# Second attention of a fused graph network: the bf16 parts of each head on GpSimd

## The chip, the cores and the metric

One NeuronCore of a Trainium2 chip runs the whole kernel in one launch. The metric is the device time in microseconds, lower being better. TensorE multiplies matrices, VectorE and ScalarE do elementwise work, GpSimd (POOL in the profile) does elementwise work and issues some DMAs, SyncE issues the others.

## What is computed

Four layers over a graph of 2048 nodes with 512 features, each behind a layer norm and a relu and added to its input. Layers 0 and 3 are graph attentions. The change is in the attention of layer 3, with 8 heads of 64 columns:

```python
Wh = jnp.einsum('nf,hfd->hnd', x, W)
e_src = jnp.einsum('hnd,hd->hn', Wh, a1)
e_dst = jnp.einsum('hnd,hd->hn', Wh, a2)
e = jax.nn.leaky_relu(e_src[:, :, None] + e_dst[:, None, :], ALPHA)
e = jnp.where(adj[None] > 0, e, NEG)
att = jax.nn.softmax(e, axis=-1)
h = jnp.einsum('hnm,hmd->hnd', att, Wh)
```

An exponential of a leaky relu of a sum of two scores is one of two products of exponentials, by the sign of the sum. So the kernel makes 0/1 masks (neighbours with a positive sum, and the other neighbours), and TensorE multiplies them with values that are weighted once with exp(s2) and once with exp(0.2 s2). To keep near f32 precision with bf16 operands, each weighted value is split in three bf16 parts, whose sums are added at the end.

## The kernel before, in words

`build_attention` (line 516) serves both attentions. For layer 3 it is called with 8 heads, `terms` = 3, `separate` = True and `direct` = []. Then a head has NU = 2 units g of UW = 1024 rows, G = 16 units in all; a unit has two halves c of 512 rows (IT = 4 tiles of 128), and the 2048 neighbours are NB = 4 blocks b of JB = 4 tiles j.

- SyncE loads the row of first scores for each g, broadcast to all partitions (`s1_wide`, two buffers).
- ScalarE, `steps(g, b)` (line 591): four activations L601 of 128x1024 write the steps of a block into the mask ring. From g = 2 on it waits until TensorE has used this block of unit g-2 in its second half.
- VectorE, `make_masks(g, b)` (line 658): L666 ands the steps with the adjacency, L669 makes the other mask; both are int32 operations of 128x1024 on SBUF. Masks have two buffers, by g.
- The parts of a head: `weigh` (L678, VectorE) makes `weighted`, 128x2080 f32, from `values` and `exp_s2`; `hi_part` (L611, ScalarE) rounds it to bf16 into `parts`; `rest_part` (L683, VectorE) subtracts this; `mid_part` (L616, ScalarE) rounds the rest; `lo_part` (L689, VectorE) subtracts that into the third part and raises `parts_ready`. In the order of the engines they stand between the mask blocks of the head's first unit; for head 0 `weigh` comes ahead of all. `parts` has two buffers, by head, `weighted` has one.
- TensorE (line 759) loops over pairs of heads. For each g and c it waits for `sums_out` at 2g+c+1, which says that the PSUM sums of the same half of unit g-1 have been read, at the start of a head for `parts_ready`, and in the first half for each block's masks. 128 matmuls (L781 and L788 in turn) make a half; `masks_used` rises by one per block.
- VectorE, `rows_out(q)` (line 699), for half q = 2g+c: two reductions L709 read the three terms of the sums from PSUM (and raise `sums_out`), L717, L720, L723 and L725 scale, add, divide and write the head's result.

The order on VectorE is written out by hand (lines 732 to 756): for unit g the masks of blocks 0 and 1, `rows_out(2(g-2)+1)`, the masks of blocks 2 and 3, `rows_out(2(g-1))`. GpSimd has nothing in this stage but a semaphore increment (line 587).

Of the kernel before, what the change touches and what calls it, by code (L numbers as in the profile page):

```python
# [40 lines left out]
ALU = mybir.AluOpType  # L41
# [3 lines left out]
P = 128  # L45
# [470 lines left out]
def build_attention(nc, name, settle, heads, keep, adj8, s1_dram, ring, terms, separate, direct):  # L516
# [14 lines left out]
    with ExitStack() as stack:  # L531
# [40 lines left out]
        with nc.Block() as block:  # L572
# [11 lines left out]

            @block.gpsimd
            def _(pool):
                settle(pool)

            @block.scalar
            def _(act):  # L590
                def steps(g, b):
                    if b == 0:
                        act.wait_ge(s1_loaded[g % 2], 16 * (g // 2 + 1))
                    if g >= 2:

                        act.wait_ge(masks_used, NB * (2 * (g - 2) + 1) + b + 1)
                    for j in range(b * JB, (b + 1) * JB):
                        if j in direct:
                            continue

                        op = nc.scalar.activation(mask[g % 2][:, j, :].bitcast(F8), s1_wide[g % 2][:], ACT.Relu,  # L601
                                                  bias=step_bias[:, j, g // NU:g // NU + 1], scale=STEP_SCALE,
                                                  saturate=False)
                    op.then_inc(steps_ready, 1)

                def hi_part(head):

                    act.wait_ge(weighted_ready, head + 1)
                    if head >= 2:
                        act.wait_ge(masks_used, NB * 2 * NU * (head - 1))  # L610
                    nc.scalar.mul(part(head, 0), weighted[:],  # L611
                                  1.0 if terms == 3 else 1.0 / LO_SCALE).then_inc(hi_ready, 1)

                def mid_part(head):
                    act.wait_ge(rest_ready, head + 1)
                    nc.scalar.copy(part(head, 1), weighted[:]).then_inc(mid_ready, 1)  # L616

                def low_sums(q):

                    act.wait_ge(masks_used, NB * (q + 1))  # L620
                    act.wait_ge(sums_out, q + 2)
                    nc.scalar.mul(low[:], by_term(q)[:, :, :, 1, :], 1.0 / LO_SCALE).then_inc(low_out, 1)

                for g in range(G):
                    head = g // NU
                    for b in range(NB):
                        steps(g, b)
                        if terms == 2:
                            if b == 1 and g >= 2:
                                low_sums(2 * (g - 2) + 1)  # L630
                            if b == (3 if g else 0):
                                hi_part(head)
                            if b == 3 and g >= 1:
                                low_sums(2 * (g - 1))
                        elif g % NU == 0:
                            if b == (1 if g else 0):
                                hi_part(head)
                            if b == (2 if g else 1):
                                mid_part(head)
                if terms == 2:  # L640
                    low_sums(2 * (G - 2) + 1)
                    low_sums(2 * (G - 1))
                    low_sums(2 * (G - 1) + 1)

            @block.vector
            def _(dve):
# [31 lines left out]
                    nc.vector.tensor_tensor(weighted[:].rearrange("p (j s) c -> p j s c", s=2), v_rows, exps,  # L678
                                            ALU.mult).then_inc(weighted_ready, 1)

                def rest_part(head):
                    dve.wait_ge(hi_ready, head + 1)
                    nc.vector.tensor_tensor(weighted[:], weighted[:], part(head, 0),  # L683
                                            ALU.subtract).then_inc(rest_ready, 1)

                def lo_part(head):
                    if terms == 3:
                        dve.wait_ge(mid_ready, head + 1)
                        nc.vector.tensor_tensor(part(head, 2), weighted[:], part(head, 1),  # L689
                                                ALU.subtract).then_inc(parts_ready, 1)  # L690
                        return
                    dve.wait_ge(hi_ready, head + 1)
                    nc.vector.scalar_tensor_tensor(out=part(head, 1), in0=part(head, 0), scalar=-LO_SCALE,
                                                   in1=weighted[:], op0=ALU.mult, op1=ALU.add).then_inc(lo_ready, 1)
# [31 lines left out]
                                            recip[:].broadcast_to([P, IT, dh]), ALU.mult).then_inc(row_step, 1)  # L726

                dve.sem_inc(sums_out, 2)
                weigh(0)
                if direct:  # L730
                    direct_masks(0, 0)
                for g in range(G):
                    head, first = g // NU, g % NU == 0
                    for b in range(NB):
                        if direct and NB * g + b + 1 < NB * G:
                            direct_masks((NB * g + b + 1) // NB, (b + 1) % NB)
# [5 lines left out]
                        if terms == 2:  # L742
                            if b == 1 and g:
                                weigh(head)
                            if b == (3 if g else 0):
                                lo_part(head)
                        elif first:
                            if b == 0 and g:
                                weigh(head)
                            if b == (1 if g else 0):  # L750
                                rest_part(head)
                            if b == (2 if g else 1):
                                lo_part(head)
                rows_out(2 * (G - 2) + 1)
                rows_out(2 * (G - 1))
# [991 lines left out]
```

## Time and profile before

| | us |
|---|---|
| median of 3 runs | 1703.85 (1703.72 to 1708.27) |
| the profiled execution, its own time | 1704.42 |
| its span on the core | 1702.8 |
| TensorE matmuls busy | 1472.8 (86%) |
| VectorE busy | 1055.4 (62%) |
| ScalarE busy | 884.4 (52%) |
| GpSimd busy | 253.3 (15%) |
| TensorE's granted clock, mean | 0.939 of full speed |

Times inside the span are microseconds from its start. The second attention lies between about 1202 and 1600 us. Engines are PE (TensorE), DVE (VectorE), ACT (ScalarE) and POOL (GpSimd); L666 is line 666 of the kernel. What stands in brackets behind an instruction is how long its engine sat idle before it and what released it. Busy matmuls overlap each other, so their pitch (start to start) is what counts, and spans of GpSimd are rough.

### The profile page before, as it was taken

Reading aid. Unit: us, or ns where it says so; the run is one execution under the profiler, and the core shown is the slowest. Engines: PE = TensorE matmul, PEld = TensorE weight load, DVE = VectorE, ACT = ScalarE, POOL = GpSimd, SP = SyncE. Lnnn points to the kernel's source line nnn. Section 1 sums busy time; section 2 is a strip of 40 time slices with the busy share of each in tenths; the row PEclk is TensorE's granted clock in tenths of the full one; section 3 lists DMA queues with packets and bytes.
Section 4 is the critical chain, followed back from the end, with each engine's and each line's share of the span. In section 5 each row is a group of like instructions: output and inputs, shape, how many; then the busy total and the mean of one; then the engine's idle time right before and its main releaser. Section 6 shows DMA issues by size and latency. Waiting matters only on the chain. (4 is left out here: it accounts for less than half of the span.)

```text
span 1702.8 us, 37180 instructions
## 1 busy us (share of the span) xinstructions
PE 1472.8 (86%) x15478; PEld 1119.1 (66%) x15478; DVE 1055.4 (62%) x1491; ACT 884.4 (52%) x913; POOL 253.3 (15%) x330
## 2 busy tenths in 40 slices
PE   6976699998999685999659989989489999999698
PEld 3636699998999332444324434445389999999586
DVE  4356988888984474656442242233588788877473
ACT  2309998988982372111141110022698787876053
POOL 3620000000000132333220000058100000000023
PEclk9997899999999897999969989999699999999899
DMA  8501110110100324344310022200100000000123
GB/s 161 74 13 69 52 53 28 53 53 28 53 28 3 99 101 147 127 147 147 134 52 0 1 74 74 81 7 0 40 26 26 14 26 27 26 27 2 63 75 99
DMA packets 35636, 98.30 MB, mean 58 GB/s; under 512 B 3936, under 2 KB 4832, under 8 KB 31328
## 3 DMA queue, kind: packets, MB, share of 16 engines
q1 hardware_dynamic: 29776, 70.66, 12.5%
q0 software_dynamic: 5696, 25.17, 5.9%
q8 instruction: 137, 2.24, 0.6%
q14 instruction: 27, 0.22, 0.0%
HBM read 91.23 MB, written 17.17 MB: 64 GB/s over the span
## 5 line engine op out<-in xcount | busy, mean ns | idle before, releaser
L781 PE MATMUL att_ps_sums<-att_parts,all_ring 128*128 128x132 f16 (+1 forms) x6144 | 737.4, 233 | 90.1 <-issue 34.2
L601 ACT ACTIVATE all_ring<-att_s_wide,keep_step_bias 128x1024 fp8e4<-128x1024 f32 (+1 forms) x432 | 604.6, 1484 | 89.6 <-PE att_ps_sums L788 52.0
L781 PEld LDWEIGHTS att_ps_sums<-att_parts,all_ring 128*128 128x128 fp8e4 x6144 | 574.9, 99 | 93.3 <-issue 92.6
L788 PE MATMUL att_ps_sums<-att_minus,all_adj 128*128 128x66 f16 x4096 | 374.8, 195 | 0.0
L788 PEld LDWEIGHTS att_ps_sums<-att_minus,all_adj 128*128 128x128 fp8e4 x4096 | 368.3, 99 | 0.0
L788 PE MATMUL att_ps_sums<-att_parts,all_ring 128*128 128x195 bf16 x2048 | 362.2, 251 | 0.0
L666 DVE TENSOR_TENSOR all_ring<-all_ring,all_adj 128x2048 int32<-128x2048 int32 (+1 forms) x128 | 224.3, 1753 | 61.2 <-ACT all_ring L601 59.9
L788 PEld LDWEIGHTS att_ps_sums<-att_parts,all_ring 128*128 128x128 fp8e4 x2048 | 202.0, 99 | 0.7
L1093 PE MATMUL norm_prod_hi<-all_ring,all_values_or_sym 128*128 128x512 f16 x256 | 98.7, 385 | 34.1 <-PEq L1281 34.1
L653 DVE TENSOR_SCALAR all_ring<-att_s_wide,keep_neg_s 128x2048 uint8<-128x2048 f32 x80 | 101.0, 1280 | 38.8 <-PE att_ps_sums L788 35.5
L1093 PE MATMUL lin_prod_hi<-all_ring,all_adj 128*128 128x512 f16 x256 | 97.9, 382 | 20.7 <-DMA lin_bias<-in_b 20.7
L1093 PE MATMUL second_prod_hi<-all_ring,all_adj 128*128 128x512 f16 x256 | 99.5, 389 | 8.2 <-DVE second_y L1110 4.1
L1093 PE MATMUL second_prod_lo<-all_ring,all_adj 128*128 128x512 f16 x256 | 99.4, 388 | 0.0
L1093 PE MATMUL norm_prod_lo<-all_ring,all_values_or_sym 128*128 128x512 f16 x256 | 98.5, 385 | 0.0
L1093 PE MATMUL lin_prod_lo<-all_ring,all_adj 128*128 128x512 f16 x256 | 97.8, 382 | 0.0
L1503 POOL TENSOR_TENSOR mlp_xb<-mlp_x,mlp_b 128x512 f32<-128x512 f32 x16 | 22.3, 1394 | 463.9 <-DMA mlp_x<-after_l 410.1
L186 ACT ACTIVATE proj_h<-all_ring,proj_ln_shift,proj_ln_rstd 128x512 f32 (+1 forms) x32 | 26.0, 814 | 118.3 <-POOL proj_ln_shift L180 117.8
L169 POOL TENSOR_TENSOR out_ln_rstd<-out_ln_var_eps,all_neg_half 128x1 f32<-128x1 f32 x16 | 8.8, 549 | 514.0 <-DVE out_ln_neg_mean L163 514.0
L376 DVE COPY all_values_or_sym<-proj_ps_v 128x512 f32 (+1 forms) x32 | 22.1, 692 | 95.6 <-PE proj_ps_s L439 95.6
L669 DVE TENSOR_TENSOR all_ring<-all_adj,all_ring 128x1024 int32<-128x1024 int32 x64 | 78.4, 1225 | 2.2
L709 DVE TENSOR_REDUCE att_sums<-att_ps_sums 128x260 f32<-128x780 f32 x64 | 58.9, 961 | 31.6 <-PE att_ps_sums L788 31.6
L1093 PEld LDWEIGHTS norm_prod_hi<-all_ring,all_values_or_sym 128*128 128x128 fp8e4 x256 | 25.4, 99 | 66.1 <-issue 36.8
(167 smaller groups left out, 1920.9 us busy)
## 6 DMA issues: line engine op xcount, KB each, us to landing
att_s_wide<-s_rows SPq DMA_DIRECT2D x16, 1024.0 KB, 4.7
lin_adj_rows<-in_adj POOLq DMA_DIRECT2D x16, 1024.0 KB, 5.1
att_s_wide<-s_rows SPq DMA_DIRECT2D x16, 512.0 KB, 3.7
all_ring<-in_x SPq DMA_DIRECT2D x16, 256.0 KB, 7.5
all_adj<-in_adj_t POOLq DMA_DIRECT2D x4, 1024.0 KB, 32.8
out_x<-in_x SPq DMA_DIRECT2D x16, 256.0 KB, 2.8
after_l<-out_x SPq DMA_DIRECT2D x16, 256.0 KB, 2.7
lin_x<-after_l SPq DMA_DIRECT2D x16, 256.0 KB, 2.9
```

The source lines that it names most:

```text
L169: nc.gpsimd.tensor_tensor(self.rstd[par][:], self.var_eps[par][:], self.consts["neg_half"][:, 0:1], ALU.pow).then_inc(self.rstd_done, 1)
L186: return self.nc.scalar.activation(out, x, ACT.Relu, bias=self.shift[par][:], scale=scale[par][:])
L376: nc.vector.tensor_copy(values[:, t, :, 0:dh], ps_v[par][:].rearrange("p (h d) -> p h d", h=heads))
L601: op = nc.scalar.activation(mask[g % 2][:, j, :].bitcast(F8), s1_wide[g % 2][:], ACT.Relu, bias=step_bias[:, j, g // NU:g // NU + 1], scal ...
L653: op = nc.vector.tensor_scalar(mask[g % 2][:, j, :], s1_wide[g % 2][:], keep["neg_s2"][:, j, g // NU:g // NU + 1], ONE_F8, ALU.is_gt, ALU. ...
L666: nc.vector.tensor_tensor(made, made, near, ALU.bitwise_and).then_inc(mask_made, 1)
L669: nc.vector.tensor_tensor(words(other[g % 2][:, js, :]), near, made, ALU.bitwise_xor).then_inc(other_made, 1)
L709: op = nc.vector.tensor_reduce(sums[:, :, s, :], by_term(q)[:, :, s].rearrange("p i n c -> p i c n"), AX_X, ALU.add)
L781: nc.tensor.matmul(out[:, 0:width], mask[p][:, j, near].bitcast(F8), parts[u][:, j, 0:width], start=(opens_bank and q == 0), stop=(j == T ...
L788: mm = nc.tensor.matmul(out[:, side:2 * side], rest_of, b_terms, start=False, stop=(j == T - 1), skip_group_check=True)
L1093: mm = self.nc.tensor.matmul(out[par][:], self.matrix[:, j, t * P:(t + 1) * P], self.parts[:, j, n, :], start=(j == 0), stop=(j == T - 1))
L1503: nc.gpsimd.tensor_tensor(xb[par][:], x[par][:], b4[:], ALU.add).then_inc(xb_ready, 1)
```

## The change

In the attention with three terms, VectorE and ScalarE no longer make the parts. GpSimd runs `make_parts(head)` for all heads in order. For head 2 and later it first waits until TensorE has used up head-2. It then makes five passes of 128x2080, all with two operands: `values` times `exp_s2` into `weighted` and once more into the first part in bf16; `weighted` minus the first part into the second part (bf16) and then in place; `weighted` minus the second part into the third. What was a rounding copy is now the rounding of an arithmetic result as it is written. The attention with two terms keeps its code.

```diff
             @block.gpsimd
             def _(pool):
+                def make_parts(head):
+
+                    if head >= 2:
+                        pool.wait_ge(masks_used, NB * 2 * NU * (head - 1))
+                    if head:
+                        pool.wait_ge(parts_ready, head)
+                    v_rows = values[:, :, head:head + 1, :].broadcast_to([P, T, 2, c1])
+                    exps = exp_s2[:, :, head, :].unsqueeze(3).broadcast_to([P, T, 2, c1])
+                    whole = weighted[:].rearrange("p (j s) c -> p j s c", s=2)
+                    first = part(head, 0).rearrange("p (j s) c -> p j s c", s=2)
+                    nc.gpsimd.tensor_tensor(whole, v_rows, exps, ALU.mult)
+                    nc.gpsimd.tensor_tensor(first, v_rows, exps, ALU.mult).then_inc(hi_ready, 1)
+                    pool.wait_ge(hi_ready, head + 1)
+                    nc.gpsimd.tensor_tensor(part(head, 1), weighted[:], part(head, 0),
+                                            ALU.subtract).then_inc(mid_ready, 1)
+                    pool.wait_ge(mid_ready, head + 1)
+                    nc.gpsimd.tensor_tensor(weighted[:], weighted[:], part(head, 0),
+                                            ALU.subtract).then_inc(rest_ready, 1)
+                    pool.wait_ge(rest_ready, head + 1)
+                    nc.gpsimd.tensor_tensor(part(head, 2), weighted[:], part(head, 1),
+                                            ALU.subtract).then_inc(parts_ready, 1)
+
                 settle(pool)
+                if terms == 3:
+                    for head in range(heads):
+                        make_parts(head)
...
-                    nc.scalar.mul(part(head, 0), weighted[:],
-                                  1.0 if terms == 3 else 1.0 / LO_SCALE).then_inc(hi_ready, 1)
-
-                def mid_part(head):
-                    act.wait_ge(rest_ready, head + 1)
-                    nc.scalar.copy(part(head, 1), weighted[:]).then_inc(mid_ready, 1)
+                    nc.scalar.mul(part(head, 0), weighted[:], 1.0 / LO_SCALE).then_inc(hi_ready, 1)
...
-                        elif g % NU == 0:
-                            if b == (1 if g else 0):
-                                hi_part(head)
-                            if b == (2 if g else 1):
-                                mid_part(head)
...
-                def rest_part(head):
-                    dve.wait_ge(hi_ready, head + 1)
-                    nc.vector.tensor_tensor(weighted[:], weighted[:], part(head, 0),
-                                            ALU.subtract).then_inc(rest_ready, 1)
-
                 def lo_part(head):
-                    if terms == 3:
-                        dve.wait_ge(mid_ready, head + 1)
-                        nc.vector.tensor_tensor(part(head, 2), weighted[:], part(head, 1),
-                                                ALU.subtract).then_inc(parts_ready, 1)
-                        return
...
-                weigh(0)
+                if terms == 2:
+                    weigh(0)
...
-                        elif first:
-                            if b == 0 and g:
-                                weigh(head)
-                            if b == (1 if g else 0):
-                                rest_part(head)
-                            if b == (2 if g else 1):
-                                lo_part(head)
```

## Rows read from the trace of the kernel before

**Rows 1.** Stretch of the stage: us, busy us (x count) of PE, PEld, DVE, ACT, POOL, clock, DMA.
```profile
1400.00:1500.00 100.00, 97.75 (x1114) 97.29 (x1112) 83.69 (x91) 82.14 (x77) 0.00 (x0) 0.98 0.07 26
```
**Rows 2.** Groups by line and form, 1202 to 1600 us: busy us, mean ns | idle before.
```profile
L601 ACT ACTIVATE all_ring<-att_s_wide,keep_step_bias 128x1024 fp8e4<-128x1024 f32 x256 | 268.4, 1134 | 46.4 <-PE att_ps_sums L788 38.1 <-DMA att_s_wide<-s_rows 8.3
...
L666 DVE TENSOR_TENSOR all_ring<-all_ring,all_adj 128x1024 int32<-128x1024 int32 x64 | 78.2, 1221 | 47.7 <-ACT all_ring L601 46.6
L709 DVE TENSOR_REDUCE att_sums<-att_ps_sums 128x260 f32<-128x780 f32 x64 | 58.9, 961 | 31.6 <-PE att_ps_sums L788 31.6
L678 DVE TENSOR_TENSOR att_weighted<-all_values_or_sym,keep_exp_s 128x2080 f32<-128x2080 f32 x8 | 18.6, 2319 | 0.8 <-PEq L293 0.8
```
**Rows 3.** TensorE in time: start, us, instruction [idle before <-releaser].
```profile
1221.75 0.32 PE L781 MATMUL att_ps_sums<-att_parts,all_ring 128*128 128x195 bf16 x1 [20.56 <-DVE att_parts L689]
...
1248.06 0.24 PE L781 MATMUL att_ps_sums<-att_parts,all_ring 128*128 128x195 bf16 x1 [2.06 <-DVE att_sums L709]
...
1270.08 0.25 PE L788 MATMUL att_ps_sums<-att_parts,all_ring 128*128 128x195 bf16 x1
...
1272.79 0.24 PE L781 MATMUL att_ps_sums<-att_parts,all_ring 128*128 128x195 bf16 x1 [2.46 <-DVE att_sums L709]
...
1506.41 0.32 PE L781 MATMUL att_ps_sums<-att_parts,all_ring 128*128 128x195 bf16 x1 [2.52 <-issue]
...
1509.30 0.25 PE L781 MATMUL att_ps_sums<-att_parts,all_ring 128*128 128x195 bf16 x1
```
**Rows 4.** VectorE in time, a mask block, a `rows_out` and the next block.
```profile
1505.09 1.22 DVE L666 TENSOR_TENSOR all_ring<-all_ring,all_adj 128x1024 int32<-128x1024 int32 x1
...
1507.49 1.84 DVE L709 TENSOR_REDUCE att_sums<-att_ps_sums 128x260 f32<-128x780 f32 x2
...
1510.85 1.22 DVE L666 TENSOR_TENSOR all_ring<-all_ring,all_adj 128x1024 int32<-128x1024 int32 x1
```
**Rows 5.** GpSimd by line: ns min/median/max, first and last start (L180 by group).
```profile
L322 POOL TENSOR_TENSOR all_ring<-all_ring x32: 1262/1267/1395, 27.9 to 1198.1; 128x512 f32<-128x512 f32 x32
...
L319 POOL TENSOR_TENSOR all_ring<-all_values_or_sym x32: 1034/1040/1151, 26.8 to 1197.0; 128x512 f32 x20, 128x512 f32<-128x512 f32 x12
...
L927 POOL TENSOR_TENSOR out_split_rest<-out_h,all_ring x16: 1149/1158/1417, 585.4 to 653.2; 128x512 f32<-128x512 f32 x16
...
L180 POOL TENSOR_TENSOR proj_ln_shift<-proj_ln_neg_mean,proj_ln_rstd 128x1 f32<-128x1 f32 x32 | 6.1, 189 | 2.5
```
**Rows 6.** Meetings of GpSimd and VectorE in time, and L1594 by line.
```profile
686.00 2.29 DVE L1247 SCALAR_TENSOR_TENSOR all_values_or_sym<-lin_adj_rows,all_values_or_sym 128x2048 fp8e4<-128x2048 f32 x1
686.56 1.78 POOL L176 TENSOR_TENSOR all_ln_scale<-lin_ln_rstd,all_dinv 128x1 f32<-128x1 f32 x1 [0.18 <-POOL lin_ln_rstd L169]
...
1640.00 1.43 POOL L1503 TENSOR_TENSOR mlp_xb<-mlp_x,mlp_b 128x512 f32<-128x512 f32 x1 [2.99 <-DVE mlp_y L1615]
1640.58 1.40 DVE L1594 SCALAR_TENSOR_TENSOR mlp_mixed<-all_values_or_sym,all_has_neighbour,mlp_lonely_mean 128x512 f32<-128x512 f32 x1 [0.28 <-DVE mlp_lonely_mean L1590]
...
L1594 DVE SCALAR_TENSOR_TENSOR mlp_mixed<-all_values_or_sym,all_has_neighbour,mlp_lonely_mean x16: 750/1400/1520, 1604.1 to 1669.6; 128x512 f32<-128x512 f32 x16
```
**Rows 7.** Both engines in time at the end of the projection.
```profile
1196.99 1.04 POOL L319 TENSOR_TENSOR all_ring<-all_values_or_sym 128x512 f32<-128x512 f32 x1 [0.73 <-DVE proj_s L381]
...
1197.15 1.23 DVE L397 SCALAR_TENSOR_TENSOR all_ring<-proj_s 128x128 f32<-128x128 f32 x2
...
1198.11 1.40 POOL L322 TENSOR_TENSOR all_ring<-all_ring 128x512 f32<-128x512 f32 x1
...
1199.46 1.28 POOL L328 TENSOR_TENSOR all_value_sum<-all_value_sum,all_values_or_sym 128x520 f32<-128x520 f32 x1
1199.54 0.69 DVE L404 TENSOR_REDUCE proj_largest<-all_ring 128x1 f32<-128x512 f32 x1 [0.70 <-POOL all_ring L322]
```
**Rows 8.** VectorE in time at the start of the stage.
```profile
1202.52 2.33 DVE L678 TENSOR_TENSOR att_weighted<-all_values_or_sym,keep_exp_s 128x2080 f32<-128x2080 f32 x1 [0.84 <-PEq L293]
1210.78 1.23 DVE L666 TENSOR_TENSOR all_ring<-all_ring,all_adj 128x1024 int32<-128x1024 int32 x1 [5.93 <-ACT all_ring L601]
```

More of the change, by code:

```diff
@@ L732, in _ @@
                 for g in range(G):
-                    head, first = g // NU, g % NU == 0
+                    head = g // NU
                     for b in range(NB):
```

## The prediction

> **What bounds the kernel now.** I read the views in this order. First the busy time by stretch of the second attention: between 1400 and 1500 us TensorE's matmuls fill 97.75 of 100 us, VectorE 83.69, ScalarE 82.14 and GpSimd nothing [rows 1]. So this stage is bound by TensorE, with VectorE some 16% from being full, and an idle engine is offered the work. Then the groups by line: a mask block costs VectorE two operations of 1.22 us (L666; L669 is alike), each preparation pass over 128x2080 costs it 2.32 us (L678; L683 and L689 are alike), ScalarE needs 1.13 us for each of four steps of a block, at most 4.5 us, and the two reductions of a `rows_out` take 0.96 us each [rows 2]. Then the matmuls in time. The stage's first matmul starts at 1221.75, after 20.56 us of waiting for the last part of head 0 (L689). One work unit g (two half-passes c, 256 matmuls) runs from 1248.06 to 1270.08, one pitch of 0.09 more being its end: 22.1 us for g, 11.05 for a half-pass, 44.2 for a head. Head 1 starts at 1272.79. At the edge of TensorE's loop, once in two heads, there is a wait of its own: 2.52 us of idle before 1506.41, or 2.8 from the last start, and until 1509.30 the matmuls start at the slower pitch of 0.16 us, which costs 18 x 0.077 = 1.4 us more [rows 3]. There are three such edges, ahead of heads 2, 4 and 6.
>
> Last, the order on VectorE, in the stretch where g has four blocks: a block (L666, L669) starts 2.40 us before the reductions that follow it, and a whole `rows_out` (L709 to L725) takes 3.36 us, of which 1.87 are reductions and 1.49 the three small operations and the reciprocal [rows 4].
>
> **What TensorE asks for.** A half-pass c of g may start when the reductions of the same c of g-1 are done (`sums_out`), and c = 0 of g also needs the mask blocks of g. VectorE does blocks 0 and 1 of g, the rows of (g-2, c = 1), blocks 2 and 3, the rows of (g-1, c = 0). So if a head starts on TensorE at time 0 with unit g, VectorE is then about to do block 1 of g+1, and must be through with [block 1, rows, blocks 2 and 3, reductions] by 22.1 us, when TensorE wants (g+1, c = 0). Its own work there is 2.5 + 1.9 + 1.5 + 2.5 + 2.5 + 1.9 = 12.8 us. That is the 9 us of slack on which the change lives.
>
> **The change, removed.** Per head VectorE loses 3 x 2.32 = 7.0 us and ScalarE 3.9 us of passes. Neither engine sets the pace once the first head runs, so I count nothing for it, except that two waits of TensorE in head 0 (2.3 and 2.7 us before 1248.06 and 1272.79) lie inside the start-up sum below.
>
> **Added on GpSimd: five passes over 128x2080 per head.** Its rows [rows 5]: an addition of 128x512 f32 takes 1267 ns, a multiplication whose two operands are the same tensor 1040, a subtraction with an f16 operand 1158, and a one-element multiplication 0.19 us, which I take as the fixed part. Per element that is (1267-189)/511 = 2.11 ns, 1.67 and 1.90. For 2080 elements: 4.58, 3.65 and 4.13 us. The three subtractions read f32 and bf16, nearest to the 1158 row: 3 x 4.13 = 12.4. The two multiplications read two different f32 tensors (with stride-0 axes, which no row shows). I take 4.58, the row with two f32 operands, and keep 3.65 as the lower end. A head then costs 9.2 + 12.4 = 21.6 us (19.7 to 22.9, the latter with all five at 4.58), and 0.3 for four handovers to itself of 0.08. On an engine of its own this would hide well: a chain starts when TensorE has finished head h-2, and has 44 us.
>
> **But GpSimd and VectorE exclude one another.** A one-element GpSimd multiplication (L176), 0.19 us elsewhere, takes 1.78 us when it meets a VectorE operation with two SBUF operands (L1247): it starts at 686.56 and ends with it, at 688.3. The other way, L1594 on VectorE starts at 1640.58 in the middle of a GpSimd addition (1640.00 to 1641.43) and takes 1.40 us; its shortest instance is 0.75 [rows 6]. At the end of the projection the two alternate: L397 (two operations in 1.23 us) is held until L319 ends at 1198.03, its second one then slips in, and GpSimd's next addition grows to 1.40. A VectorE reduction beside GpSimd's 1.28 us addition keeps its 0.69 us [rows 7]. So two-operand operations are serial with GpSimd's, each pass as a whole, and reductions are not. The Trainium skill (page "SBUF — State Buffer", section "Who interferes with whom") states it as an exclusive lock on the shared port pair: a VectorE instruction with two SBUF inputs and a GpSimd instruction that reads SBUF block each other fully, whichever came first. By that rule, as by the rows, the stage slows down; if the lock did not hold for these operations the result would be the third case below.
>
> L666, L669, L717, L720 and L725 all have two SBUF operands.
>
> **Sum for a middle head (1, 3, 5).** At time 0 GpSimd starts the parts of the next head but one. VectorE's 12.8 us becomes 12.8 - 1.9 (the first reductions run beside a GpSimd pass) + 21.6 + 0.3 = 32.8 us, whatever the order of turns, if GpSimd gets a turn between any two operations. TensorE wants the result at 22.1: it waits 10.7 us, then pays 1.4 for the slower pitch after an idle time [rows 3]: 12.1. The rest of the head has no GpSimd work: VectorE needs 8.4 us per half-pass of 11.05 and is back in its place by the next head. For heads 2, 4 and 6 the loop edge (2.8 + 1.4 us) is already paid after time 0, so TensorE asks at 26.3: 6.5 + 1.4 = 7.9. Chains for heads 2 to 7 run in heads 1 to 6: 3 x 12.1 + 3 x 7.9 = 60 us. Head 7 has none.
>
> **Sum for the start.** Parts of heads 0 and 1 are made one after the other from 1202.5, where VectorE starts its first pass now; the masks of g = 0 cannot start before 1210.8 [rows 8]. With alternate turns the ten passes lie around the eight mask operations of g = 0: 1202.5 + 2 x 21.6 + 8 x 1.23 + 0.8 = 1256.3 until its last block. TensorE has then only that block of the first half-pass left: 2.8 + 1.4 us, a second half-pass of 11.05, and g = 1 of 22.1 (whose masks are ready at about 1256.3 + 10), so head 1 starts at 1293.6 in place of 1272.8: 20.8 us later. The parts themselves would be ready at about 1229; it is the masks that are late.
>
> Total: 1704.4 (this execution's own time, 1702.8 of span and 1.6 around it; the median of the runs is 1703.85, so the same within 0.6) + 60 + 20.8 = **1785 us**. With multiplications at 3.65 it is 6 x 1.9 + 3.7 = 15 less, 1770; with all five at 4.58 it is 11 more, 1796.
>
> **The rivals.** (a) GpSimd gets a turn only where VectorE reduces or idles. Then three passes (13.3 us) fall before the decisive reductions: 10.9 + 13.3 = 24.2, a wait of 2.1; the last two (8.3) hit the next half-pass, 24.2 + 8.4 + 8.3 - 1.9 = 39.0 against 35.3, a wait of 3.7. Middle heads lose 5.8, those after a loop edge 1.6; six heads 22, the start about as above: 1747. Rows 7 speak against it, since GpSimd's addition came right behind a VectorE operation that another followed.
> (b) The other side, no slowdown: the wide mask operations don't exclude GpSimd, or only for a fraction of a pass. It decides at 9 us of blocking per head in the 22 us window; below that TensorE sees none. Then only the first parts are late, 1202.5 + 21.9 = 1224.4 against 1221.6, +2.9, and the two waits in head 0 go, -5.0: 1702. For it: the wide int32 operations of L666 and L669 are other forms than L1247 and L1594, which collided. Against it: both directions are in the rows.
> (c) The stride-0 operands make the two multiplications twice as dear: 9.2 us more per chain, 6 x 9.2 + 18 = +73, 1858. No row shows such operands.
> That the change does not do what it says can hardly be: the old calls are gone and TensorE's condition is the new count.
>
> **Chances and range.** The forecast with its price bounds 0.72, (a) 0.17, (b) 0.06, (c) 0.05. The range 1740 to 1805 takes in the price bounds (1770 to 1796), 9 us above for handovers that I have not counted, and most of (a); (b) and (c) stay out. A difference under 0.3% (5 us) is about what a measurement of this kernel cannot tell from none: faster 0.02, within 0.3% 0.04, slower 0.94, the first two from (b).
>
> **What would show it.** Right: L666 and L669 with means well over 1.22 us and single ones near 5.8 (a pass and itself); L717 to L725 alike; L709 unchanged at 0.96; GpSimd passes stretched by at most about 1.2 us; one TensorE wait of 6 to 11 us in the middle of each of heads 1 to 6, ended by L709 or L669, and none in head 7; a first g broken in pieces, its masks done near 1256. Wrong: masks at 1.22 us beside a running GpSimd pass (b); two small waits per head in place of one (a); TensorE waiting for the parts of heads 1 to 7, which would mean that the passes are far dearer than the rows say (c).

## The result and the profile after

The changed kernel takes 1759.09 us (median of 4 runs, 1756.99 to 1762.48) against 1706.06 beside it: ratio 1.0308, interval 1.0275 to 1.0341. It is 53 us slower, inside the range on record (1740 to 1805) and 26 us under the forecast of 1785.

TensorE's waits in the second attention of the changed kernel (engine, line and tile, what it waited for, us in total, times, the longest):

```profile
PE att_ps_sums L780 <- DVE att_sums L714: 29.9, 9, 6.1
PE att_ps_sums L780 <- POOL att_parts L606: 22.8, 1, 22.8
PE att_ps_sums L780 <- DVE all_ring L684: 12.3, 3, 6.6
PE att_ps_sums L780 <- issue: 6.9, 3, 2.4
```

Before, the wait for the first parts was 20.56 us and the reductions (L709, now L714) cost 2.1 and 2.5 us in head 0 [rows 3]. Now the reductions cost 29.9 us and in head 0 masks (L684) cost 12.3. After head 0 TensorE never waits for parts. The groups of VectorE and GpSimd, changed kernel, same columns as [rows 2] and [rows 5]:

```profile
L684 DVE TENSOR_TENSOR all_ring<-all_adj,all_ring 128x1024 int32<-128x1024 int32 x64 | 113.1, 1767 | 2.2
L681 DVE TENSOR_TENSOR all_ring<-all_ring,all_adj 128x1024 int32<-128x1024 int32 x64 | 112.3, 1755 | 40.2 <-ACT all_ring L626 40.0
L714 DVE TENSOR_REDUCE att_sums<-att_ps_sums 128x260 f32<-128x780 f32 x64 | 58.9, 960 | 22.9 <-PE att_ps_sums L787 22.8
L600 POOL TENSOR_TENSOR att_parts<-att_weighted,att_parts 128x2080 bf16<-128x2080 f32 x8 | 37.9, 4735 | 0.6
L725 DVE TENSOR_TENSOR att_sums<-att_sums 128x260 f32<-128x260 f32 x32 | 35.7, 1115 | 1.1
```

The mask operation L681 (L666 before, 1221 ns) now has a mean of 1755 ns, with the same operands. L725 (L720 before, 0.43 us) has 1115. The reductions, which read PSUM, kept 960 ns. How this comes about shows in head 1 of the changed kernel, both engines in time (start, us, instruction):

```profile
1296.10 3.70 POOL L597 TENSOR_TENSOR att_weighted<-all_values_or_sym,keep_exp_s 128x2080 f32<-128x2080 f32 x1 [40.01 <-PE att_ps_sums L787]
1299.76 4.68 POOL L598 TENSOR_TENSOR att_parts<-all_values_or_sym,keep_exp_s 128x2080 bf16<-128x2080 f32 x1
1304.52 4.84 POOL L600 TENSOR_TENSOR att_parts<-att_weighted,att_parts 128x2080 bf16<-128x2080 f32 x1
1309.44 4.04 POOL L603 TENSOR_TENSOR att_weighted<-att_weighted,att_parts 128x2080 f32<-128x2080 f32 x1
1313.56 4.05 POOL L606 TENSOR_TENSOR att_parts<-att_weighted,att_parts 128x2080 bf16<-128x2080 f32 x1
```

```profile
1296.29 4.60 DVE L681 TENSOR_TENSOR all_ring<-all_ring,all_adj 128x1024 int32<-128x1024 int32 x1 [1.68 <-ACT all_ring L626]
1300.92 4.60 DVE L684 TENSOR_TENSOR all_ring<-all_adj,all_ring 128x1024 int32<-128x1024 int32 x1
1305.45 1.83 DVE L714 TENSOR_REDUCE att_sums<-att_ps_sums 128x260 f32<-128x780 f32 x2
1307.31 2.33 DVE L722 TENSOR_TENSOR att_sums<-att_sums,keep_row_factor 128x260 f32<-128x260 f32 x1
1309.68 4.09 DVE L725 TENSOR_TENSOR att_sums<-att_sums 128x260 f32<-128x260 f32 x1
...
1314.02 3.88 DVE L730 TENSOR_TENSOR all_values_or_sym<-att_sums,att_recip 128x256 f32<-128x256 f32 x1
1317.82 1.21 DVE L681 TENSOR_TENSOR all_ring<-all_ring,all_adj 128x1024 int32<-128x1024 int32 x1
...
1322.61 1.84 DVE L714 TENSOR_REDUCE att_sums<-att_ps_sums 128x260 f32<-128x780 f32 x2
```

Each of VectorE's two-operand operations ends just behind the end of a GpSimd pass: the masks, of 1.22 us themselves, 1.1 us behind it (1300.89 against 1299.80), the small operations, of 0.43, 0.3 us behind it (1309.64 against 1309.36). The reductions at 1305.45 run beside a pass untouched. Five turns later VectorE is free again, at 1317.8, and the reductions that TensorE needs end at 1324.45. TensorE in time, changed kernel:

```profile
1307.42 0.24 PE L780 MATMUL att_ps_sums<-att_parts,all_ring 128*128 128x195 bf16 x1 [0.35 <-DVE att_sums L714]
...
1324.69 0.32 PE L780 MATMUL att_ps_sums<-att_parts,all_ring 128*128 128x195 bf16 x1 [6.05 <-DVE att_sums L714]
...
1377.13 0.24 PE L780 MATMUL att_ps_sums<-att_parts,all_ring 128*128 128x195 bf16 x1 [2.43 <-DVE att_sums L714]
...
1428.12 0.32 PE L780 MATMUL att_ps_sums<-att_parts,all_ring 128*128 128x195 bf16 x1 [6.05 <-DVE att_sums L714]
```

Heads 1, 3 and 5 each have a wait of 0.35 or 0.40 and one of 6.05 us, heads 2, 4 and 6 (behind a loop edge) one of 2.43, 3.96 and 4.25, head 7 none.

Where the time went: head 1 starts 70.3 us into the stage before (1202.52 to 1272.79) and 85.2 us after (1210.77 to 1296.0), so the start costs 14.9 us. From there to the last matmul it is 323.3 us before (to 1596.09) and 359.2 after (to 1655.18), so the heads cost 35.9. Together 50.8. The profiled executions differ by 58.1 (1762.48 against 1704.42); the rest lies ahead of the stage, in code that is the same in both. Other kernels below with that same code reached the stage anywhere between these two, and one and the same kernel at 1209.6 us in one execution and at 1205.7 in another (aligned and aligned_again).

### The profile page after: what moved, and what is told of

It reads as the page before. It is cut to its first block and busy times, and to the rows that moved or that the text cites. A ratio compares the mean times of both kernels' runs of the same rounds, so it can differ in the third digit from the quotient of the medians.

```text
span 1760.9 us, 37180 instructions
## 1 busy us (share of the span) xinstructions
PE 1491.0 (85%) x15478; PEld 1132.6 (64%) x15478; DVE 1123.5 (64%) x1467; ACT 854.1 (49%) x897; POOL 426.4 (24%) x370
## 5 line engine op out<-in xcount | busy, mean ns | idle before, releaser
L780 PE MATMUL att_ps_sums<-att_parts,all_ring 128*128 128x132 f16 (+1 forms) x6144 | 753.3, 235 | 132.0 <-issue 35.5
L780 PEld LDWEIGHTS att_ps_sums<-att_parts,all_ring 128*128 128x128 fp8e4 x6144 | 582.8, 100 | 138.5 <-issue 136.9
L787 PE MATMUL att_ps_sums<-att_minus,all_adj 128*128 128x66 f16 x4096 | 380.4, 197 | 0.0
L787 PE MATMUL att_ps_sums<-att_parts,all_ring 128*128 128x195 bf16 x2048 | 372.4, 255 | 0.0
L681 DVE TENSOR_TENSOR all_ring<-all_ring,all_adj 128x2048 int32<-128x2048 int32 (+1 forms) x128 | 258.5, 2020 | 53.8 <-ACT all_ring L626 53.5
L787 PEld LDWEIGHTS att_ps_sums<-att_parts,all_ring 128*128 128x128 fp8e4 x2048 | 204.9, 100 | 1.4
L1092 PE MATMUL lin_prod_hi<-all_ring,all_adj 128*128 128x512 f16 x256 | 98.3, 384 | 20.6 <-DMA lin_bias<-in_b 20.6
L684 DVE TENSOR_TENSOR all_ring<-all_adj,all_ring 128x1024 int32<-128x1024 int32 x64 | 113.1, 1767 | 2.2
L597 POOL TENSOR_TENSOR att_weighted<-all_values_or_sym,keep_exp_s 128x2080 f32<-128x2080 f32 x8 | 30.6, 3819 | 196.9 <-PE att_ps_sums L787 195.1
L714 DVE TENSOR_REDUCE att_sums<-att_ps_sums 128x260 f32<-128x780 f32 x64 | 58.9, 960 | 22.9 <-PE att_ps_sums L787 22.8
L1092 PEld LDWEIGHTS norm_prod_hi<-all_ring,all_values_or_sym 128*128 128x128 fp8e4 x256 | 25.2, 98 | 65.5 <-issue 35.9
```

The source lines that it names most:

```text
L597: nc.gpsimd.tensor_tensor(whole, v_rows, exps, ALU.mult)
L681: nc.vector.tensor_tensor(made, made, near, ALU.bitwise_and).then_inc(mask_made, 1)
L684: nc.vector.tensor_tensor(words(other[g % 2][:, js, :]), near, made, ALU.bitwise_xor).then_inc(other_made, 1)
L714: op = nc.vector.tensor_reduce(sums[:, :, s, :], by_term(q)[:, :, s].rearrange("p i n c -> p i c n"), AX_X, ALU.add)
L780: nc.tensor.matmul(out[:, 0:width], mask[p][:, j, near].bitcast(F8), parts[u][:, j, 0:width], start=(opens_bank and q == 0), stop=(j == T ...
L787: mm = nc.tensor.matmul(out[:, side:2 * side], rest_of, b_terms, start=False, stop=(j == T - 1), skip_group_check=True)
```

## Experiments

**Does blocking alone do it?** The kernel before keeps its parts and gets idle work on GpSimd that nobody waits for, as much as in the change, for heads 2 to 7.

```diff
...
+                    for head in range(2, heads):
+                        pool.wait_ge(masks_used, NB * 2 * NU * (head - 1))
+                        for n in range(5):
+                            pool.wait_ge(extra_step, 5 * (head - 2) + n)
+                            nc.gpsimd.tensor_tensor(flat, near[:, 0:2080], near[:, 2080:4160], ALU.add).then_inc(extra_step, 1)
```

> The kernel before, its parts untouched, with GpSimd making five extra passes of 128x2080 with two f32 operands (read from the adjacency, written to a scratch tensor that nobody reads) for each of heads 2 to 7, started where the changed kernel starts its chains. Nobody waits for them. Theory (exclusion: VectorE's two-operand operations and a GpSimd pass are serial): the masks of heads 1 to 6 are late as in the changed kernel, and a little more, as an f32 addition is priced 4.58 us and VectorE still has its own 7 us of parts: 55 to 70 us over before, about 1766. Rival (the changed kernel is slow since TensorE waits for a longer chain of parts, or since the order of work is another): nobody waits for these passes, so the time is that of before within 3 us.

Measured: 1798.29 us, ratio 1.0537 (1.0511 to 1.0563), 92 over before. The direction is that of exclusion and rules the rival out; the size is above the 55 to 70. The trace tells why:

```profile
L597 POOL TENSOR_TENSOR att_extra<-all_adj 128x2080 f32<-128x2080 f32 x30 | 150.9, 5028 | 256.7 <-PE att_ps_sums L798 254.8
...
1430.59 0.32 PE L791 MATMUL att_ps_sums<-att_parts,all_ring 128*128 128x195 bf16 x1 [18.09 <-DVE att_sums L719]
```

A pass takes 5.03 us with its turn, against means of 3.8 to 4.7 for the five in the change. And VectorE, which still makes its own parts, enters heads 1, 3 and 5 one `rows_out` behind its place: in head 3, which begins at 1401.3, TensorE already waits at the first half-pass (its last matmul before this one starts at 1412.25) and not at 22 us.

**What do the two share?** The same with ten GpSimd operations per chain, once memsets, once multiplications by a number.

```diff
-                        for n in range(5):
+                        for n in range(10):
...
-                            nc.gpsimd.tensor_tensor(flat, near[:, 0:2080], near[:, 2080:4160], ALU.add).then_inc(extra_step, 1)
+                            nc.gpsimd.memset(flat, 1.0).then_inc(extra_step, 1)
```

> The same extra work by GpSimd, but ten memsets of 128x2080 f32 per chain (about 2.1 us each from the 539 ns of 128x520, 21 us in all), so that GpSimd writes SBUF and reads nothing. Theory A (what GpSimd and VectorE share in turn is the way in which operands are read; the Trainium skill, page SBUF - State Buffer, section Who interferes with whom, says so): no change, 1706 within 3 us, mask operations at 1.22 us. Theory B (any GpSimd pass excludes them): about 20 us of exclusion per chain as in the changed kernel, 1740 to 1765.

Measured: 1709.96 us, ratio 1.0018 (1.0005 to 1.0031). The group of mask operations and that of the memsets:

```profile
L596 POOL MEMSET att_extra<- 128x2080 f32 x60 | 109.9, 1831 | 210.0 <-PE att_ps_sums L797 206.9
L678 DVE TENSOR_TENSOR all_ring<-all_adj,all_ring 128x1024 int32<-128x1024 int32 x64 | 78.4, 1225 | 2.2
```

110 us of writing by GpSimd, and not one mask operation is held. TensorE's waits in the stage are those of before as well (20.8, 7.7 and 3.9 us, before 20.6, 7.3 and 4.5). The median is 3.8 us over before, just outside the 3 us of theory A. That 0.18% stays unexplained: the profiled execution, 1703.48 us, was one of the fastest, and its stage is no longer than before's.

```diff
-                        for n in range(5):
+                        for n in range(10):
...
-                            nc.gpsimd.tensor_tensor(flat, near[:, 0:2080], near[:, 2080:4160], ALU.add).then_inc(extra_step, 1)
+                            nc.gpsimd.tensor_scalar(flat, near[:, 0:2080], 1.0, None, ALU.mult).then_inc(extra_step, 1)
```

> The same with ten passes of 128x2080 with one f32 operand (times 1.0 into scratch) per chain; the price of such a pass is in no row of before, an estimate is 2 to 4 us as it reads half as much as an addition of 4.58. Exclusion of reads: mask operations beside them take a pass and themselves, and the time is 35 to 90 us over before, by the price. Rival (only two GpSimd operands collide with two of VectorE): 1706 within 3 us.

Measured: 1849.43 us, ratio 1.0829 (1.0799 to 1.0859), 143 over before and far above the 35 to 90. This one-operand pass is dearer than any with two, and there are ten in a chain:

```profile
L597 POOL TENSOR_SCALAR att_extra<-all_adj 128x2080 f32<-128x2080 f32 x60 | 350.0, 5833 | 127.7 <-PE att_ps_sums L798 123.2
...
1305.80 1.21 DVE L676 TENSOR_TENSOR all_ring<-all_ring,all_adj 128x1024 int32<-128x1024 int32 x1
1307.04 4.56 DVE L679 TENSOR_TENSOR all_ring<-all_adj,all_ring 128x1024 int32<-128x1024 int32 x1
```

One f32 operand is enough to hold VectorE. By the means of its groups (L676, L679 and L727) all 60 passes together held VectorE for 176 us, which is 2.9 us for each pass and not its 5.8; in x_read 30 passes held it for 120 us, 4.0 each. The rows of x_price below show why. So it is reading by GpSimd, of one operand or two, that excludes VectorE's two-operand operations, and writing does not. That is what the Trainium skill says on the page "SBUF — State Buffer", section "Who interferes with whom"; the three runs agree in this.

**Do start and heads add up?** Heads 0 and 1 made as before, heads 2 to 7 by GpSimd's unchanged `make_parts`.

```diff
-                        elif g % NU == 0:
+                        elif g % NU == 0 and head < 2:
...
-                        elif first:
+                        elif first and head < 2:
...
+                    for head in range(2, heads):
+                        make_parts(head)
```

> Heads 0 and 1 made by VectorE and ScalarE as before, heads 2 to 7 by GpSimd as in the changed kernel. The stage's start then costs what it did before, and only the six chains are left: by the changed trace the start took 14.9 us of the stage's 50.8 and the heads 35.9, so 1706 + 36 = 1742 (1738 to 1747). Rival (the start hides behind the later waits, or the later ones behind it, so that the two don't add): within 3 us of the changed kernel's 1759, or of 1706 + 51.

Measured: 1749.87 us, ratio 1.0249 (1.0224 to 1.0275), 44 over before and 9 under the changed kernel. Neither expectation holds in full: only 9 of the start's 15 us come back. Head 1 now begins with VectorE late by its own passes, and its wait falls at the first half-pass and is longer:

```profile
1300.33 0.32 PE L806 MATMUL att_ps_sums<-att_parts,all_ring 128*128 128x195 bf16 x1 [11.03 <-DVE att_sums L734]
```

In the changed kernel head 1 has 0.35 and 6.05. The other heads are as there.

**Is there a threshold?** GpSimd makes three of its five passes for heads 2 to 7 (the third part is left out, so its sums are wrong), or four (only the in-place subtraction is left out).

```diff
-                    nc.gpsimd.tensor_tensor(part(head, 1), weighted[:], part(head, 0),
-                                            ALU.subtract).then_inc(mid_ready, 1)
+                    op = nc.gpsimd.tensor_tensor(part(head, 1), weighted[:], part(head, 0), ALU.subtract)
+                    if head >= 2:
+                        op.then_inc(parts_ready, 1)
+                        return
+                    op.then_inc(mid_ready, 1)
```

> The changed kernel, in which GpSimd makes only the first three of its five passes for heads 2 to 7 (the in-place subtraction and the third part are left out, the third part of an earlier head stays). In the changed trace the decisive reductions end 28.5 us after a middle head's start; less two passes of 4.1 and the 0.4 that each turn costs that is about 19.8, under the 22.1 at which TensorE asks. Theory (blocking costs nothing up to 9 us per window, then one for one): no wait left in the heads, only the start's 15 us: 1721 (1717 to 1725). Rival (each blocked pass costs TensorE its share, proportionally): 3 of 5 passes leave 3/5 of the 36 us: 1706 + 15 + 21 = 1742.

Measured: 1718.65 us, ratio 1.0101 (1.008 to 1.0123), 15 over before: the start alone. In the heads the reductions cost TensorE 1.1 us in all:

```profile
PE att_ps_sums L783 <- DVE all_ring L687: 11.9, 3, 6.6
...
PE att_ps_sums L783 <- DVE att_sums L717: 1.1, 3, 0.4
```

```diff
-                    nc.gpsimd.tensor_tensor(weighted[:], weighted[:], part(head, 0),
-                                            ALU.subtract).then_inc(rest_ready, 1)
-                    pool.wait_ge(rest_ready, head + 1)
+                    if head < 2:
+                        nc.gpsimd.tensor_tensor(weighted[:], weighted[:], part(head, 0),
+                                                ALU.subtract).then_inc(rest_ready, 1)
+                        pool.wait_ge(rest_ready, head + 1)
```

> The same with four passes for heads 2 to 7 (only the in-place subtraction is left out). Theory: 28.5 - 4.4 = 24.1 against 22.1, so about 2 us of waiting in heads 1, 3 and 5 and none behind a loop edge: 1727 (1722 to 1731). Proportional rival: 1706 + 15 + 29 = 1750.

Measured: 1734.45 us, ratio 1.018 (1.016 to 1.02), 30 over before. That is above the 1722 to 1731. One wait of head 1, and the sum:

```profile
1321.32 0.32 PE L781 MATMUL att_ps_sums<-att_parts,all_ring 128*128 128x195 bf16 x1 [2.62 <-DVE att_sums L715]
...
PE att_ps_sums L781 <- DVE att_sums L715: 9.2, 7, 2.6
```

The decisive reductions end 25.1 us after the head's start (1295.95 to 1321.08), not 24.1: a pass less is 3.4 us less and not 4.4, since what overlaps in its turn goes with it and had to be subtracted, not added. The start and these waits make 15 + 9 = 24 us, not 30. In the profiled execution the stage, from its first instruction to its last matmul, is 25.8 us longer than before (419.3 against 393.6); no cause is shown for the rest. Three passes cost nothing in the heads, four 9 us of waits, five 30: flat up to the slack and steep behind it. The proportional rival is out (1742 and 1750 expected; 1719 and 1734 measured).

**Amount or concentration?** As start_before, with the passes of a chain apart in time.

```diff
                     nc.gpsimd.tensor_tensor(whole, v_rows, exps, ALU.mult)
+                    pool.wait_ge(masks_used, NB * 2 * NU * (head - 1) + 3)
                     nc.gpsimd.tensor_tensor(first, v_rows, exps, ALU.mult).then_inc(hi_ready, 1)
                     pool.wait_ge(hi_ready, head + 1)
+                    pool.wait_ge(masks_used, NB * 2 * NU * (head - 1) + 6)
...
+                    pool.wait_ge(masks_used, NB * 2 * NU * (head - 1) + 9)
...
+                    pool.wait_ge(masks_used, NB * 2 * NU * (head - 1) + 12)
```

> As start_before, but in each of the six chains the passes start at least three blocks of TensorE's work (8.3 us) apart instead of one behind the other. The amount of exclusion per head stays: VectorE has 4 x 8.4 = 33.6 us of its own and about 19 of blocking, less what runs beside reductions (up to 1.9 each), against 44.2 us of a head (48.4 behind an edge). If the concentration in one window makes the loss: most of the 36 us goes, 1706 + 5 to 20. If the amount per head makes it (VectorE is simply overfull): no gain over start_before, 1742.

Measured: 1718.86 us, ratio 1.0092 (1.0075 to 1.0109). With the same passes, 29 of start_before's 44 us are gone. The amount is the same in the trace too. The longest group of masks here (1225 ns unheld):

```profile
L698 DVE TENSOR_TENSOR all_ring<-all_adj,all_ring 128x1024 int32<-128x1024 int32 x64 | 107.4, 1679 | 2.2
```

By the means of all five groups of two-operand operations VectorE was held for 95.5 us in spread and for 95.0 in start_before. It is the concentration.

**Passes released where VectorE starts to reduce.**

```diff
+                    def slot(n):
+                        pool.wait_ge(masks_used, NB * (4 * (head - 1) + n))
+                        pool.wait_ge(other_made, NB * (2 * head - 1) + 2 * (n + 1))
+
+                    slot(0)
...
                     pool.wait_ge(hi_ready, head + 1)
+                    slot(1)
...
                     pool.wait_ge(mid_ready, head + 1)
+                    slot(2)
...
                     pool.wait_ge(rest_ready, head + 1)
+                    slot(3)
```

> As spread (GpSimd makes heads 2 to 7), but each pass is released at the moment at which VectorE begins the two reductions of a rows_out (two passes at the first of a head's four, one at each other), so that up to 1.9 us of each first pass runs beside reductions, which it does not block. Theory (only time in which a two-operand operation is held counts, and the held time must exceed VectorE's slack): less is held than with passes released by TensorE's progress, so faster than spread's 1718.9, 1708 to 1714 against 1706 for before. Rival (the rest of spread's 15 us is not blocking but the longer way of the parts or the loop edges): within 3 us of spread.

Measured: 1705.08 us, ratio 0.9994 (0.998 to 1.0008): the time of before, better than the 1708 to 1714. A pass and the VectorE operations around it, and the groups over the stage:

```profile
1365.17 1.84 DVE L740 TENSOR_REDUCE att_sums<-att_ps_sums 128x260 f32<-128x780 f32 x2
1365.42 3.98 POOL L612 TENSOR_TENSOR att_parts<-att_weighted,att_parts 128x2080 bf16<-128x2080 f32 x1 [6.38 <-DVE all_ring L700]
1367.05 2.65 DVE L748 TENSOR_TENSOR att_sums<-att_sums,keep_row_factor 128x260 f32<-128x260 f32 x1
...
L697 DVE TENSOR_TENSOR all_ring<-all_ring,all_adj 128x1024 int32<-128x1024 int32 x64 | 78.1, 1220 | 26.4 <-ACT all_ring L632 26.2
L748 DVE TENSOR_TENSOR att_sums<-att_sums,keep_row_factor 128x260 f32<-128x260 f32 x32 | 65.1, 2035 | 1.1
```

The masks have their 1.22 us again. What is held is the first small operation behind the reductions, for 2.2 us, when `sums_out` has already been raised. VectorE is still held, 51 us in L748 and 20 in L751 (34.1 us against 32 x 0.43), but never where TensorE waits. Together 72 us are held here and 95.5 in spread, so this run has both less of it and a better place for it, and doesn't tell the two apart.

**What does a pass cost?** Nine single passes in head 7 of the kernel before.

```diff
+                    nc.gpsimd.tensor_tensor(flat, one, two, ALU.mult).then_inc(extra_step, 1)
+                    nc.gpsimd.tensor_tensor(flat, one, two, ALU.add).then_inc(extra_step, 1)
+                    nc.gpsimd.tensor_tensor(flat, one, one, ALU.mult).then_inc(extra_step, 1)
+                    nc.gpsimd.tensor_tensor(flat4, wide, thin, ALU.mult).then_inc(extra_step, 1)
+                    nc.gpsimd.tensor_tensor(flat4, wide, thin, ALU.add).then_inc(extra_step, 1)
+                    nc.gpsimd.tensor_tensor(flat, one, near16[:, 4160:6240], ALU.subtract).then_inc(extra_step, 1)
+                    nc.gpsimd.tensor_copy(flat, one).then_inc(extra_step, 1)
+                    nc.gpsimd.tensor_scalar(flat, one, 1.0, None, ALU.mult).then_inc(extra_step, 1)
+                    nc.gpsimd.tensor_tensor(flat, one, two, ALU.subtract).then_inc(extra_step, 1)
```

> The kernel before with nine single GpSimd passes of 128x2080 in head 7's second unit, where VectorE is mostly idle; its time says nothing, the passes' own durations are wanted. One by one: multiply two f32 tensors, add them, multiply a tensor with itself, multiply and add with the stride-0 axes of the changed kernel, subtract bf16 from f32, copy, multiply by a number, subtract f32 from f32. If the operation sets the price, both multiplications of two tensors take 3.7 us and the additions 4.6; if the second operand's bytes do (self, stride-0), only the multiplications with itself and with stride 0, and the addition with stride 0, take 3.7, and the plain multiplication 4.6. Multiplying by a number should take the 5.8 us of x_copy.

Measured, in the order of the diff (waits between them left out there):

```profile
1582.31 4.58 POOL L599 TENSOR_TENSOR att_extra<-all_adj 128x2080 f32<-128x2080 f32 x1 [373.84 <-PE att_ps_sums L816]
1586.98 4.65 POOL L601 TENSOR_TENSOR att_extra<-all_adj 128x2080 f32<-128x2080 f32 x1
1591.70 3.72 POOL L603 TENSOR_TENSOR att_extra<-all_adj 128x2080 f32<-128x2080 f32 x1
1595.51 3.74 POOL L605 TENSOR_TENSOR att_extra<-all_adj 128x2080 f32<-128x2080 f32 x1
1599.32 3.75 POOL L607 TENSOR_TENSOR att_extra<-all_adj 128x2080 f32<-128x2080 f32 x1
1603.15 4.19 POOL L609 TENSOR_TENSOR att_extra<-all_adj 128x2080 f32<-128x2080 f32 x1
1607.40 1.99 POOL L611 COPY att_extra<-all_adj 128x2080 f32<-128x2080 f32 x1
1609.48 5.48 POOL L613 TENSOR_SCALAR att_extra<-all_adj 128x2080 f32<-128x2080 f32 x1
1615.04 4.56 POOL L615 TENSOR_TENSOR att_extra<-all_adj 128x2080 f32<-128x2080 f32 x1
```

Two f32 tensors cost 4.6 us, multiplied, added or subtracted. A tensor with itself, or two operands that both have stride-0 axes, cost 3.7, multiplied or added. Among these passes with two operands the operands set the price, not the operation. Some of the nine met a small VectorE operation, so part of their time is not their own.

VectorE beside the multiplication by a number (L613, 1609.48 to 1614.96):

```profile
1609.60 3.84 DVE L745 TENSOR_TENSOR att_sums<-att_sums,keep_row_factor 128x260 f32<-128x260 f32 x1
1613.47 0.43 DVE L748 TENSOR_TENSOR att_sums<-att_sums 128x260 f32<-128x260 f32 x1
...
1614.15 0.42 DVE L753 TENSOR_TENSOR all_values_or_sym<-att_sums,att_recip 128x256 f32<-128x256 f32 x1
```

L745 is held, but it ends at 1613.44, 1.5 us ahead of the pass, and the next two run at their own 0.43 and 0.42 us while the pass goes on. So this form holds VectorE for its first 3.5 us and not as a whole, while the prediction has each pass excluding as a whole. The make_parts passes did hold to their end (head 1 above).

**Head 1 too.** GpSimd makes the parts of head 1 as well, its bf16 pass ahead of everything, where the masks have not begun.

```diff
+                    else:
+                        nc.gpsimd.tensor_tensor(first, v_rows, exps, ALU.mult)
+                        pool.wait_ge(parts_ready, 1)
+                        nc.gpsimd.tensor_tensor(whole, v_rows, exps, ALU.mult).then_inc(hi_ready, 1)
...
-                    for head in range(2, heads):
+                    for head in range(1, heads):
```

> As aligned, and head 1's parts by GpSimd too: its first pass (the bf16 one, into the free parts buffer) beside VectorE's first passes, its second once head 0 is done, the other three released with the first three rows_out. Of the kernel before's two waits in head 0, the first (2.3 us) is behind masks that ScalarE's steps set and stays; the second (2.7 us, where VectorE is late through head 1's own passes) should go: 2.7 us or 0.16% under aligned, so about 1703 against 1706, hardly more than five rounds can tell. Rival (the wide passes in the start, where masks are short, cost what they give): no difference to aligned, or some us slower, with a new TensorE wait before 1250 us.

> aligned once more, on the same chip as aligned1, for the comparison of the two: 1705 within 3 us, ratio to before 0.999 within 0.0015.

Measured: aligned1 1701.87 us, ratio 0.9979 (0.9965 to 0.9993); aligned once more 1705.01, ratio 1.0003 (0.9987 to 1.0018). TensorE's waits in aligned1 for reductions and for parts made by GpSimd:

```profile
PE att_ps_sums L817 <- DVE att_sums L745: 1.3, 1, 1.3
PE att_ps_sums L817 <- POOL att_parts L617: 0.9, 1, 0.9
```

The two waits of head 0, 4.5 us together, have become 2.2. The median is about 3.6 us under before and the interval excludes 1, but the intervals of aligned1 and aligned overlap, and x_write has an unexplained 0.18% of the same size. What is shown is that GpSimd can make seven of the eight heads at no cost, and that 2.3 us of waits go; a gain beyond that is not shown.

## Why the prediction was right, and where it was off

- **What bounds the stage, and VectorE's slack.** Right: passes3 costs nothing in the heads and passes4 does. In the changed kernel nothing waits for the parts of heads 1 to 7.
- **Exclusion.** Right, shown by x_read (nobody waits for its passes), by L681's 4.60 us and by the untouched reductions. That the engines take turns, read from one row pair [rows 7], held in every chain of the changed kernel, one VectorE operation to a pass. As a rule for any GpSimd pass it fails: beside the multiplication by a number of x_price two operations ran unheld, as above. Rival (a), two small waits per head, did not come, though its 1747 was nearer to the measured time than the forecast; (b) and (c) did not either.
- **The price of a pass: mis-sized.** I took 4.58 us for the two multiplications because their operands are two f32 tensors. They took 3.70 undisturbed, the lower end that I had kept. x_price names the cause: both operands have a stride-0 axis, and it is the operands that count (which of the two matters is not separated). By the prediction's own figure this is 15 of the 26 us. The subtractions took 4.04 (4.13 predicted).
- **The turns: counted too dear.** I added pass and operation in full and kept 9 us more for handovers in the range. In the trace a first subtraction (L600) takes 3.98 us alone (at 1218.25) and 4.84 with a mask operation's turn in it, so the turn adds 0.86 us and not 1.22: each hides about 0.4 us, and handovers have the other sign. A middle head's sum of 32.8 came out as 28.4 (1296.10 to 1324.45): 2.0 from the prices, 0.3 from three blocks taken at 2.5 us where [rows 4] has 2.40, and 2.1 from five turns. In the start ten passes with eight mask operations took 46.4 us (1210.77 to the end of the last one, 1252.29 + 4.88) in place of 53.8, and head 1 started 14.9 us late in place of 20.8.
- **Middle heads and loop edges.** The pattern was right. The waits were 6.4 us in place of 10.7 and 2.4 to 4.3 in place of 6.5, below the 6 to 11 us that were to show it right: 36 us with the slower pitch in place of 60.
- **Start and heads taken as independent.** True for the changed kernel, but not in general: start_before returned only 9 of the start's 15 us, as VectorE then entered head 1 late.

The step that failed is thus the sum of the chain, in two of its terms and both in one direction; the mechanism and its places stand. That the time still fell inside the range is partly luck: 1759 lies under 1770, the lowest that the price bounds gave, in the part of the range that was there for rival (a).

## What to carry to other kernels

Before elementwise work goes to an idle GpSimd, count the operands of what VectorE does meanwhile: per head VectorE gave up three passes, 7.0 us, and was held for 15 us by GpSimd's five (123 us over the 40 passes, by the means of its five groups). In these runs such work was free beside reductions from PSUM, or where nobody waited for what it held: the same five passes a head cost 44 us one behind the other, 15 when spread, and nothing when released at the start of VectorE's reductions.

## What the runs showed of the hardware that I had not expected

- A GpSimd multiplication by a number, one f32 operand of 128x2080, takes 5.48 us in x_price and 5.83 on average in x_copy, more than any two-operand form (3.7 to 4.65), while a copy of the same tensor takes 1.99 and a memset 1.83. In x_price it held VectorE for its first 3.5 us only.
- Stride-0 axes in both operands make a two-operand GpSimd pass cheaper (3.74 against 4.58 us), as does the same tensor twice (3.72).
- GpSimd's writing does not hold VectorE at all: 60 memsets beside the masks left them at 1225 ns.
